# Giving up the filler products on TensorE between the last image's attention and the last stage

### Which function is being tuned?

```python
h = _L0_tok_ref(x, ...)                       # deformable attention, 8 images
h = jnp.concatenate([h, _L0_txt_ref(...)], axis=1)
h = h + _L0_attn_ref(_layernorm(h), ...)      # gradient over all tokens, one step, read with new weights
h = h + _L0_ffn_ref(_layernorm(h), ...)       # router, top 2 of 6 experts
...
def loss_fn(params):                          # inside _L0_attn_ref
    preds = _lmm(Ws_, bs_, keys).reshape(-1, D)
    per_tok = jnp.mean((preds - values.reshape(-1, D)) ** 2, axis=-1)
    return jnp.sum(per_tok * alr)
gWs, gbs = jax.grad(loss_fn)((Ws, bs))
retrieved = _lmm(nWs, nbs, queries)           # nWs, nbs: after the AdamW step
```

### What does the change do?

Five calls of `keep_busy` behind the loop are taken out (19, 2, 4 and 1 products in one function, 1 in the other; the calls at the kernel's start stay), and the argument with them. Each product is two matmul instructions in the trace.

```diff
--- before.py
+++ after.py
@@ -363,18 +363,16 @@
             store(SLOTS - 1)
             sp.wait_ge(stored, 16 * SLOTS)
 
-        def last_slot_tensor(pe, keep_busy, transpose4, gradients):
+        def last_slot_tensor(pe, transpose4, gradients):
             ident = par("ident")
             z2, v, lr, k0 = b_k, b_v[0], b_v[1], b_w
 
             def mm(dst, w, src, start=True, stop=True):
                 return pe.matmul(dst[:, :], w, src[:, :], start=start, stop=stop, skip_group_check=True)
 
-            keep_busy(19)
             pe.wait_ge(sem("normed"), LAST_SLOT)
             pe.wait_ge(read("dz2t"), LAST_SLOT - 1)
             transpose4(b_aux[1], T["u"]).then_inc(made("u"), 1)
-            keep_busy(2)
             pe.wait_ge(read("u"), LAST_SLOT)
             pe.wait_ge(read("dz1t"), LAST_SLOT - 1)
             mm(b_aux[2], par("mw1"), T["uT"]).then_inc(made("z1"), 1)
@@ -387,8 +385,6 @@
             mm(k0, par("mk"), T["uT"]).then_inc(made("k0"), 1)
             pe.wait_ge(sem("s2_ready"), 1)
             mm(v, ident, T["s2"], start=False).then_inc(made("v"), 1)
-            keep_busy(4)
-            keep_busy(1)
             pe.wait_ge(sem("dz2_done"), LAST_SLOT)
             mm(z2, par("mw2t"), T["dz2"]).then_inc(made("dk"), 1)
             transpose4(b_aux[2], T["dz2"]).then_inc(made("dz2t"), 1)
@@ -472,7 +468,7 @@
             sync()
             dve.tensor_tensor(grad[:, 0:256], grad[:, 0:256], b_aux[0][:, 0:256], ALU.add).then_inc(sem("grad_whole"), 1)
 
-        def phase23_tensor(pe, keep_busy):
+        def phase23_tensor(pe):
             ident = par("ident")
 
 
@@ -1117,8 +1112,8 @@
             last_before = lambda name: PRIME + IMAGES
             gradients(PRIME + IMAGES, AUX, last_now, last_before)
             pe.wait_ge(smp_copied, PRIME + IMAGES * CHUNKS)
-            last_slot_tensor(pe, keep_busy, transpose4, gradients)
-            phase23_tensor(pe, keep_busy)
+            last_slot_tensor(pe, transpose4, gradients)
+            phase23_tensor(pe)
 
 
         @block.scalar
```

### Where does the old version spend its time?

The page is one execution under the profiler, slowest core; times in us unless marked ns, Lnnn a source line. Parts: engine busy times, 40 slices in busy tenths (PEclk is TensorE's granted clock), DMA queues, the critical chain, the costliest instruction groups (busy, mean ns, idle before and its releaser), DMA issues.

```text
span 866.7 us, 12755 instructions
## 1 busy us (share of the span) xinstructions
PE 653.9 (75%) x3871; PEld 465.7 (54%) x3871; DVE 692.1 (80%) x1717; ACT 318.1 (37%) x824; POOL 496.6 (57%) x526
## 2 busy tenths in 40 slices
PE   5486767687776767776776677677668888999997
PEld 4374566466655655654575556556556654433321
DVE  6697988797888788887977897889779779978644
ACT  1143225223321431242224134222332337776774
POOL 4677777777777777777777777777775000000000
PEclk9588988989699997999989799899997999999999
DMA  6243343334333433343343334333332000235665
GB/s 223 86 158 104 104 153 107 103 105 155 103 103 103 151 105 105 111 144 106 106 151 105 106 103 153 106 105 103 105 106 86 1 1 0 56 95 131 166 166 144
DMA packets 32863, 95.86 MB, mean 111 GB/s; under 512 B 9788, under 2 KB 10776, under 8 KB 31560
## 3 DMA queue, kind: packets, MB, share of 16 engines
q0 software_dynamic: 24896, 67.35, 26.0%
q1 hardware_dynamic: 7728, 28.01, 11.1%
q10 hardware_dynamic: 216, 0.22, 0.1%
HBM read 93.03 MB, written 2.51 MB: 110 GB/s over the span
## 4 chain that ended last, share of the span: by engine, by line
POOL 54%; issue 19%; PE 17%; DVE 7%; DMA 1%; POOLq 1%; ACT 0%; SPq 0%; DVEq 0%
POOL gath L894 54%; PE b_kv L561 3%; PE b_v L573 3%; PE b_aux L602 2%; PE b_w L602 1%; PE b_smp L573 1%; DMA xref<-x_ref 1%; PE b_kv L371 1%; PE b_aux L582 1%; PE b_aux L527 1%; PE b_aux L549 1%; DVE gathw L1581 1%; PE b_aux L537 0%; PE b_aux L520 0%; DVE ho L1477 0%
## 5 line engine op out<-in xcount | busy, mean ns | idle before, releaser
L894 POOL DMA_INDIRECT gath<-x_pairs,row x512 | 486.7, 951 | 163.4 <-issue 155.7
L1581 DVE TENSOR_TENSOR gathw<-gath,b_w 128x512 f32<-128x512 f32 x256 | 158.5, 680 | 97.2 <-DMA gath<-x_pairs,row 96.7
L1083 PE MATMUL b_smp<-w_early,gathw 128*128 128x128 f32 x1024 | 165.3, 315 | 81.2 <-DVE gathw L1581 81.2
L1083 PEld LDWEIGHTS b_smp<-w_early,gathw 128*128 128x128 f32 x1024 | 133.1, 160 | 126.3 <-DVE gathw L1581 118.2
L1094 PE MATMUL b_kv<-w_late,smpT 128*128 128x128 f32 x512 | 118.3, 318 | 101.7 <-DVE h_all L1483 97.6
L1094 PEld LDWEIGHTS b_kv<-w_late,smpT 128*128 128x128 f32 x512 | 90.5, 221 | 119.4 <-issue 104.3
L1134 ACT ACTIVATE smpT<-b_smp 128x512 f32<-128x512 f32 x64 | 38.2, 597 | 180.6 <-PE b_smp L1083 180.4
L1477 DVE TENSOR_REDUCE ho<-av 128x64 f32<-128x512 f32 x66 | 63.9, 968 | 0.0
L1095 PE MATMUL b_v<-w_late,smpT 128*128 128x128 f32 x256 | 60.3, 325 | 0.0
L1269 ACT ACTIVATE prob<-score 128x64 f32<-128x64 f32 x64 | 16.4, 256 | 106.9 <-DVE score L1488 106.9
L1095 PE MATMUL b_kv<-w_late,smpT 128*128 128x128 f32 x256 | 53.5, 293 | 0.0
(11 more groups left out here) (420 smaller groups left out, 1210.7 us busy)
## 6 DMA issues: line engine op xcount, KB each, us to landing
gathw<-rout_out SPq DMA_DIRECT2D x48, 256.0 KB, 4.9
xref<-x_ref SPq DMA_DIRECT2D x9, 1024.0 KB, 5.4
gath<-x_pairs,row POOLq DMA_INDIRECT x512, 2.7
tokens_out<-h_all SPq DMA_DIRECT2D x8, 256.0 KB, 2.0
w_late<-late SPq DMA_DIRECT2D x1, 2025.5 KB, 11.0
gathw<-rout_out SPq DMA_DIRECT2D x6, 192.0 KB, 4.3
w_early<-early SPq DMA_DIRECT2D x1, 424.0 KB, 3.5
rout_out<-xref ACTq DMA_DIRECT2D x8, 24.0 KB
```

The source lines that it names most:

```text
L894: pool.indirect_dma_start(dst, None, table, bass.IndirectOffsetOnAxis(ap=index.bitcast(U32), axis=0), engine_sem=index_used).then_inc(done ...
L1083: last = pe.matmul(b_smp[:, j * 128:(j + 1) * 128], gathw[:, c % 2, k, j * 128:(j + 1) * 128], ident, is_transpose=True, start=(k == 0), s ...
L1581: dve.tensor_tensor(gathw[:, c % 2, :, j * 128:(j + 1) * 128].rearrange("p k (n c) -> p n k c", n=2), gath[:, c % RING, two, :].rearrange( ...
```

### How long did it take before?

| | before |
|---|---|
| median of 3 runs | 872.96 us (869.72 to 874.61) |
| the profiled execution's own time | 868.65 us, span 866.7 us |
| TensorE busy | 653.9 us (75%) |
| VectorE busy | 692.1 us (80%) |
| GpSimd busy | 496.6 us (57%) |
| mean granted TensorE clock | 0.902 |
| the chain that ended last | GpSimd 54%, issue 19%, TensorE 17%, VectorE 7% |

### Did it help?

Run time stayed within half a per cent, up by 0.45%.

The kernel takes 874.9 us after (median of 20 runs, 870.84 to 881.37) against 870.47 us before (20 runs, 867.46 to 874.61). The ratio is 1.0045 with a 95% interval of 1.003 to 1.0059: slower by 3.9 us, between 2.6 and 5.1 us, of 870.47 us. (The medians alone differ by 4.4 us; the ratio is estimated over all runs.)

A forecast was written before the change was run, and what follows sets the result against it. The prediction saw a dependent chain through VectorE and TensorE between last image and last stage. Half clock costing 2.3 + 0.5 us, less 0.7 us from removed fillers, gave +2.1 us: 875.1 us, between 870.5 and 880.0 us.

The forecast's parts named there:

- The side and the cause: Last image to last stage: TensorE idles 679.1 to 689.06 us without fillers, clock falls to half; net +2.1 us, slower.
- The transposes: Transposes of the last image's tokens, 0.66 us from 689.06 us: at half clock they lose about 0.5 us.
- The pairs of products behind them: Products following one another on TensorE after the transposes: about 4.6 us at half loses 2.3 us.
- 4.6 us at half: Gapless TensorE work at half before full clock returns, taken from 40.96 us to 45-46 us, expected again at 689 us.
- The fillers were to give back 0.7 us: Late fillers on the path (ten instructions at 698.31 us) return about 0.5 us, the others perhaps 0.2 us.
- the predicted 2.1 us: Net loss between last image and last stage: 2.3 + 0.5 - 0.7 = +2.1 us.
- The stated danger: Pauses for ScalarE and VectorE keep half clock up to the last stage, some 24 us: about 884 us.

### Why was the prediction right, and where its sum was short?

**The side and the cause.** The prediction said that the fillers themselves take almost no time of the chain, that without them the clock falls in the idle of some 10 us, and that the loss at half clock outweighs the fillers that are saved. This is what happens, and it is the main cause of the slowdown that the traces show. Ahead of the transposes of the last image's tokens, where the block of 19 fillers stood, TensorE idles 9.82 us; the granted clock drops to 0.50 (the lower level, 1.2 GHz) 4.7 us into it and returns 5.2 us after the next product starts. The stretch from these transposes to the first product with the new weights grows from 22.22 to 23.99 us. With everything but the last filler given up it measured 24.06 us, with the block of 19 alone given up 24.79 us. With that block alone given up the kernel took 873.62 us, 1.0025 (1.0012 to 1.0038) of before.

**The terms.** The transposes were to lose 0.5 us and lost 0.43 us. The pairs of products behind them were to lose 2.3 us, for 4.6 us at half, and lost 1.67 us up to the second layer's last product: the clock was at half for 5.2 us from the transposes' start, 0.69 us of that TensorE waited for ScalarE, and only the pairs between 692.23 and 695.6 us ran slowly. So some 4.5 us of work ran at half, close to the 4.6 us taken from the kernel's start; but those count from the first product after the idle, which here means from the transposes, and the sum added the transposes a second time. The fillers were to give back 0.7 us and gave back 0.35 us: only the ten instructions behind the second layer were on the chain. The two fillers behind the transposes filled a wait for ScalarE: at the full clock it is 1.35 us from the transposes' start to the first pair with them and without them. The sum of the stretch is 0.43 + 1.67 - 0.35 = 1.75 us, where 2.1 us was predicted and the two timelines show 1.77 us.

**Where the sum was short.** The measured rise is 3.9 us, and its interval, 2.6 to 5.1 us, leaves out the predicted 2.1 us. That the median came out at 874.9 us, beside the predicted 875.1 us, is partly chance: the median of before, taken again over 20 runs, fell from 872.96 to 870.47 us. The term that the runs put in doubt is that of the small fillers (two behind the transposes, five behind the second layer, one ahead of the new weights), which were counted only as a cost. With the block of 19 kept and the small ones given up, the clock fell twice in the trace, first behind idles of 1.62 and 0.69 us and again at the end of one of 1.65 us, the stretch took 24.76 us instead of 22.22 us, and the kernel took 1.0016 (1.0 to 1.0032) of before. With the block of 19 alone given up it took 1.0025 (1.0012 to 1.0038). The two add up to 1.0041, near the 1.0045 of the whole change. This is evidence and no proof: the interval of the small ones reaches down to 1.0, the five given up alone measured 0.9995 (0.9971 to 1.0019) and the last one alone 0.9984 (0.9961 to 1.0007), the two behind the transposes were not given up alone, and the one trace of each kernel has the stretch longer with the block alone given up (24.79 us) than with the whole change (23.99 us).

**The stated danger.** The prediction named a clock that stays at half up to the last stage as the way to 884 us. It did not happen in any trace. In the four in which the clock fell in the idle ahead of the transposes it was back 2.8 to 5.4 us after their start, while products followed one another on TensorE; with the block of 19 alone kept the falls at 690.2 and 700.4 us were over by 693.6 and 703.9 us.

**What stays open.** No single trace of the change shows 3.9 us in the stretch; the two that there are, of the whole change and of all but one filler, show 1.8 us each. In neither does the second fall come that the small fillers' absence can bring; it cost about 1.3 us between the gradient's first product and the summed gradient in the trace that had it (7.61 us against 6.34 us). An estimate for a run with both is 1.8 + 1.3 = 3.1 us; how often that happens was not measured. The last stage was 1.5 us longer in the trace after (157.0 us against 155.4 us), but it measured 156.8 us with only the last filler given up and 159.8 us with the five behind the second layer given up, both with the stretch's clock at full. With those five given up the clock was at half for 13.7 us of the last stage; in the traces before and after it was at half equally long there (731.7 to 735.1 us and 740.0 to 743.4 us), so how long it was at half does not explain the 1.5 us. Nothing ties this part to the change; nor is it ruled out that some of the 3.9 us lies there. The 1.39 us in front of the transposes lie in the loop, ahead of the first filler that was given up: there the granted clock was 0.50 from 676 to 678 us in the trace after, and 1.00 in that of before.

**One value of several.** The 4.6 us at half that the prediction took from the kernel's start were one value of several. At the kernel's start all these kernels run the same code, 16 products behind an idle of 7.7 us. The full clock was back 4.6 us after the first of them in the trace of before, 2.8 us in that of the whole change and 5.0 us in that with the block of 19 alone given up. TensorE's timeline after the change:

```profile
40.90 3.29 PE L1078 MATMUL b_smp<-w_early,gathw 128*128 128x128 f32 x16 [7.74 <-DVE gathw L1576]
```

and the window of the return, first after the change, then with the block alone given up, where the first product starts at 40.92 us (the granted clock is the third number from the end):

```profile
43.00:44.00 1.00, 1.00 (x8) 1.00 (x7) 1.00 (x4) 0.00 (x0) 0.70 (x1) 0.67 0.44 131
...
45.00:46.00 1.00, 1.00 (x7) 1.00 (x6) 1.00 (x4) 0.32 (x1) 0.71 (x1) 0.54 0.28 70
```

The Trainium skill, "TensorE: Matmul & The Clock Gate", Part 1 (The HAM clock gate), says that the point where the clock comes back varies from run to run for the same kernel. The 2.8 to 5.0 us of the same code agree with it. The same section says that "the ramp penalty is <1% of a typical kernel span"; the 0.43 + 1.67 = 2.1 us lost at half in the stretch, 0.24% of this kernel, agree.

### What carries over to other kernels?

Products that nobody reads can pay where TensorE feeds a dependent chain after an idle stretch: here 27 of them, most off the chain, were worth 0.45% of the kernel. Price them by what the granted clock does in the stretch behind them, not by their busy time, and take them out one group at a time: the block in the long wait was worth 0.25%, and by one trace small groups in short waits can be worth something too. A single trace shows where the clock fell in that run; the mean cost needs many timed runs, because the fall and the return move from trace to trace even in code that no change touched.

### What did the runs show that had not been expected?

The clock fell with TensorE far from idle: with the block of 19 kept and the small ones given up, TensorE had been at work for 8.37 us up to 686.4 us, then paused 1.62 us, worked 0.66 us, paused 0.69 us, and was at half in the pair of 690.45 us, which took 1.91 us. The same pause of 1.65 us ahead of the gradient's first product went with a fall in that kernel (the pair behind it took 2.07 us) and without one in three others: with only the five behind the second layer given up (1.12 us), with the whole change (1.12 us), and with all but the last filler given up (1.13 us).

Fillers can also do harm when they come too late: with the block of 19 alone given up, behind an idle of 9.70 us, the two fillers after the transposes ran at half for 1.91 us and held up the first pair of the chain, which started 2.59 us after the transposes instead of the 1.78 us of the whole change.
